# Each Gram matrix as half the high part times both parts, plus its own transpose; squares of the distances by a bias column

### Which function is being tuned?

```python
# x: (32, 256, 512), adj: (256, 256) symmetric 0/1 with a full diagonal
def layer0(h, adj):                       # per sample, N = 256 nodes, D = 512
    z_l, z_g, v = h @ W_lang.T, h @ W_grav.T, h @ W_V.T
    zn  = z_l / norm(z_l)
    A_l = maximum(zn @ zn.T, 0) * not_eye
    sq  = sum(z_g * z_g)                  # per row
    d2  = maximum(sq + sq.T - 2 * z_g @ z_g.T, 0)
    A_g = exp(-d2 / (2 * sigma**2)) * not_eye
    K   = w * row_norm(A_l * adj) + (1 - w) * row_norm(A_g * adj)
    return (K @ v) @ W_O.T
x = layernorm(x + layer0(x, adj))
x = layernorm(x + attention(x, L1...))    # leaky scores, softmax, adj as weights, relu
x = layernorm(x + attention(x, L2...))
x = layernorm(x + adj.T @ x + bias)
```

### What does the change do?

`split_product` with three matmuls a block is replaced in the Grams by `half_product` with two: the stationary operand is half the high part, the moved ones are the high and the low part. ScalarE writes `z_h` halved, VectorE makes `z_l` from it, for both pairs; GpSimd does this for V alone. Each product is copied to SBUF by ScalarE (GE, GG), turned by four transposes on TensorE into its bank again (LT, HB), and VectorE adds the turned one to the copy. In GG the copy carries the negated squares as a bias column. The spread of the squares through a bank and its copy `half_sq_bc` are gone, the diagonal of GL is read from SBUF, the Relu before the exponential scales by -2, and the lists of stages are written anew.

```diff
@@ -22,45 +22,45 @@
...
-    GL.0.1 GG.0.0 RB.0.0 GG.0.1 HB.0.0 RB.0.1 ZL.1.0 ZL.1.1 ZL.1.2 HB.0.1 GL.1.0 KT.0.0 ZL.1.3 ZG.1.0 KT.0.1 KV.0.0
...
+    ZG.0.3 GL.0.1 GG.0.0 LT.0.1 RB.0.0 RB.0.1 HB.0.0 GG.0.1 ZL.1.0 ZL.1.1 HB.0.1 ZL.1.2 GL.1.0 KT.0.0 ZL.1.3 LT.1.0
+    ZG.1.0 KT.0.1 GL.1.1 RB.1.0 ZG.1.1 ZG.1.2 KV.0.0 ZG.1.3 LT.1.1 GG.1.0 KV.0.1 HB.1.0 GG.1.1 RB.1.1 V.1.0 HB.1.1
...
@@ -136,10 +136,10 @@
         if kind == "P":
             if early:
                 return a[0] == n
-            return (s in ("ZL", "ZG", "V") and a[0] % 2 == n or s in ("RB", "HB", "KT") and a[0] == n
+            return (s in ("ZL", "ZG", "V") and a[0] % 2 == n or s in ("RB", "KT") and a[0] == n
                     or s == "KV" and a[0] == 1)
         if kind == "G":
-            return s in ("GL", "GG") and a[0] == n or s == "KV" and a[0] == 0 or s == "WO" and a[0] == n
+            return s in ("GL", "LT", "GG", "HB") and a[0] == n or s == "KV" and a[0] == 0 or s == "WO" and a[0] == n
         if kind == "Y":
             return s in ("YA", "YB") or s == ("QK", "QT")[n] or s == "DEN" and n == 0 or early and a[0] == 2 + n
         return s == "WO" and a[0] == 2 + n
@@ -202,7 +202,7 @@
         v_h, v_l = sb("v_h", [P, KD, D], F32R), sb("v_l", [P, KD, D], F32R)
         lang = sb("lang", [P, 2, NT, N])
         grav = sb("grav", [P, 2, NT, N])
-        half_sq_bc = sb("half_sq_bc", [P, 2, N])
+        on_diagonal = sb("on_diagonal", [P, 2, NT, P])
         kt_h, kt_l = sb("kt_h", [P, 2, NT, N], F32R), sb("kt_l", [P, 2, NT, N], F32R)
         xt_in_late = sb("xt_in_late", [P, 2, D], over="kt_h")
         z_whole, v_whole = sb("z_whole", [P, KD, D], over="z_l"), sb("v_whole", [P, KD, D], over="v_l")
@@ -322,7 +322,7 @@
 
         def pooled(kind, pair):
 
-            return not first(pair)
+            return kind == "V" and not first(pair)
 
         def half_of(stage, which):
 
@@ -421,6 +421,13 @@
                     for a, b in ((sh, mh), (sh, ml), (sl, mh)):
                         last = pe.matmul(outap, a, b, start=start and m == 0, stop=stop and m == n - 1)
                         m += 1
+                return last
+
+            def half_product(outap, parts):
+
+                for k, (half, moved_half, moved_low) in enumerate(parts):
+                    pe.matmul(outap, half, moved_half, start=k == 0, stop=False)
+                    last = pe.matmul(outap, half, moved_low, start=False, stop=k == KD - 1)
                 return last
 
             def take(b, pair, key):
@@ -526,9 +533,7 @@
                     m = slice(h * N, (h + 1) * N)
                     for j in range(NT):
                         c = slice(h * N + j * P, h * N + (j + 1) * P)
-                        mm = split_product(b.t[:, j * N:(j + 1) * N],
-                                           [(z_h[:, k, c], z_l[:, k, c], z_h[:, k, m], z_l[:, k, m]) for k in range(KD)],
-                                           True, True)
+                        mm = half_product(b.t[:, j * N:(j + 1) * N], [(z_h[:, k, c], z_h[:, k, m], z_l[:, k, m]) for k in range(KD)])
                     mm.then_inc(b.full, 1)
                 return do
 
@@ -545,14 +550,19 @@
                     mm = spread(pb[h].t[:, j * P:(j + 1) * P], cols[:, h, R, j:j + 1])
                 mm.then_inc(pb[h].full, 1)
 
-            def hb(pair, h):
-                take(pb[h], pair, ("HB", h))
-                if first(pair):
-                    pe.wait_ge(small_in, 16 * SMALL_LOADS)
-                pe.wait_ge(grav_hsq.sem, grav_hsq.after(pair, ("GG", h)))
-                for j in range(NT):
-                    mm = spread(pb[h].t[:, j * P:(j + 1) * P], cols[:, h, HSQ, j:j + 1])
-                mm.then_inc(pb[h].full, 1)
+            def turned(key, t):
+                def do(pair, h):
+                    b = gb[h]
+                    half = {"LT": "GL", "HB": "GG"}[key]
+                    take(b, pair, (key, h))
+                    if first(pair):
+                        pe.wait_ge(small_in, 16 * SMALL_LOADS)
+                    pe.wait_ge(b.free, b.read(pair, (half, h)))
+                    for mt in range(NT):
+                        for j in range(NT):
+                            mm = pe.transpose(b.t[:, mt * N + j * P:mt * N + (j + 1) * P], t[:, h, j, mt * P:(mt + 1) * P], ident[:])
+                    mm.then_inc(b.full, 1)
+                return do
 
             def kt(pair, h):
                 take(pb[h], pair, ("KT", h))
@@ -646,7 +656,7 @@
 
             schedule("PE", {"WO": fold, "ZL": project("ZL", wl_h, wl_l), "ZG": project("ZG", wg_h, wg_l),
                             "V": project("V", wv_h, wv_l), "GL": gram("GL", "ZL"), "GG": gram("GG", "ZG"), "RB": rb,
-                            "HB": hb, "KT": kt, "KV": kv, "YA": half_of(y, "YA"), "YB": half_of(y, "YB"),
+                            "LT": turned("LT", lang), "HB": turned("HB", grav), "KT": kt, "KV": kv, "YA": half_of(y, "YA"), "YB": half_of(y, "YB"),
                             "QK": qk_rows, "QT": k_rows, "U": apply, "DEN": den, "L3": l3})
 
         @block.scalar
@@ -701,7 +711,7 @@
                         bv = (gb, pb)[e // 2][1]
                         act.wait_ge(bv.full, bv.filled(pair - 1, ("KV", e // 2)))
                     to, whole = z_part(dst, b, kind, pair, e)
-                    nc.scalar.activation(to, whole, ACT.Copy).then_inc(proj_hi.sem, 1)
+                    nc.scalar.activation(to, whole, ACT.Copy, scale=1.0 if kind == "V" else 0.5).then_inc(proj_hi.sem, 1)
                     if pooled(kind, pair):
 
                         to, whole = z_part(dst_whole, b, kind, pair, e)
@@ -714,14 +724,25 @@
                 act_own.link(act, nc.scalar.activation(cols[:, h, LNS, :], cols[:, h, SS, :], ACT.Ln))
                 nc.scalar.activation(cols[:, h, R, :], cols[:, h, LNS, :], ACT.Exp, scale=-0.5).then_inc(lang_r.sem, 1)
 
-            def hb(pair, h):
-                act.wait_ge(pb[h].full, pb[h].filled(pair, ("HB", h)))
-                nc.scalar.activation(half_sq_bc[:, h, :], pb[h].t[:, 0:N], ACT.Copy).then_inc(pb[h].free, 1)
+            def ge(pair, h):
+                b = gb[h]
+                act.wait_ge(b.full, b.filled(pair, ("GL", h)))
+                if not first(pair):
+
+                    act.wait_ge(pb[h].full, pb[h].filled(pair - 1, ("KT", h)))
+                nc.scalar.activation(lang[:, h, :, :], b.t[:].rearrange("p (t n) -> p t n", t=NT), ACT.Copy).then_inc(b.free, 1)
+
+            def gg(pair, h):
+                b = gb[h]
+                act.wait_ge(grav_hsq.sem, grav_hsq.after(pair, ("GG", h)))
+                for j in range(NT):
+                    ins = nc.scalar.activation(grav[:, h, j, :], b.t[:, j * N:(j + 1) * N], ACT.Identity, bias=cols[:, h, HSQ, j:j + 1])
+                ins.then_inc(b.free, 1)
 
             def grav_exp(pair, h):
 
-                act.wait_ge(gb[h].free, gb[h].read(pair, ("GG", h)))
-                act_own.link(act, nc.scalar.activation(grav[:, h, :, :], grav[:, h, :, :], ACT.Relu, scale=-1.0))
+                act.wait_ge(gb[h].free, gb[h].read(pair, ("HB", h)))
+                act_own.link(act, nc.scalar.activation(grav[:, h, :, :], grav[:, h, :, :], ACT.Relu, scale=-2.0))
                 nc.scalar.activation(grav[:, h, :, :], grav[:, h, :, :], ACT.Exp, scale=neg_inv_s2[:, 0:1]).then_inc(grav_e.sem, 1)
 
             def kt(pair, h):
@@ -815,7 +836,7 @@
 
             schedule("ACT", {"WL": split_wl, "WS": split_wov, "WG": split_wg, "WO": fold, "SM": constants,
                              "XT": xt_split, "ZL": project("ZL", z_h, z_whole), "ZG": project("ZG", z_h, z_whole),
-                             "V": project("V", v_h, v_whole), "GL": gl, "HB": hb, "HE": grav_exp, "KT": kt, "KV": kv,
+                             "V": project("V", v_h, v_whole), "GL": gl, "GE": ge, "GG": gg, "HE": grav_exp, "KT": kt, "KV": kv,
                              "KVN": kvn, "YA": half_of(y, "YA"), "YB": half_of(y, "YB"), "QK": factor_cols,
                              "TB": k_copy, "DEN": den, "XB": bias_residual, "STA": sta, "NRM": nrm,
                              "L3": l3, "L3N": l3n})
@@ -851,7 +872,7 @@
                     nc.vector.tensor_tensor(a2[:], offdiag[:], offdiag[:], mult)
                     for j in range(NT):
                         d = offdiag[:, j, j * P:(j + 1) * P]
-                        own = lang[:, 0, j, 0:P]
+                        own = on_diagonal[:, 0, j, :]
                         dve_own.link(dve, nc.vector.tensor_scalar(own, ident[:], -1.0, 1.0, mult, add))
                         dve_own.link(dve, nc.vector.tensor_tensor(d, d, own, mult))
                 else:
@@ -868,28 +889,31 @@
                     dve.wait_ge(proj_hi.sem, proj_hi.after(pair, (kind, e)))
                     to, whole = z_part(dst_l, b, kind, pair, e)
                     part, _ = z_part(dst_h, b, kind, pair, e)
-                    nc.vector.tensor_tensor(to, whole, f32(part), sub).then_inc(b.free, 1)
```

(90 more changed lines are left out.)

4 lines of the change are left out of this document (removed).

### Where does the old version spend its time?

The page is one execution under the profiler, slowest core; times in us unless marked ns, Lnnn a source line. Parts: engine busy times, 40 slices in busy tenths (PEclk is TensorE's granted clock), DMA queues, the critical chain, the costliest instruction groups (busy, mean ns, idle before and its releaser), DMA issues.

```text
span 245.3 us, 3263 instructions; the slowest of 8 cores (244.2 to 245.3 us)
## 1 busy us (share of the span) xinstructions
PE 232.1 (95%) x1114; PEld 170.6 (70%) x1114; DVE 155.0 (63%) x394; ACT 110.9 (45%) x251; POOL 77.0 (31%) x60
## 2 busy tenths in 40 slices
PE   7899999999899999999999999999999999998960
PEld 6578899899899999998886676565544854443320
DVE  0164675231757750687753885698378959988992
ACT  2557412213246332335657466544565538417342
POOL 0575000004422062401245005616051517743540
PEclk9999999999999999999999999999999999999996
DMA  5994810000200000000015000000000000002016
GB/s 121 359 309 164 225 34 0 3 0 25 66 0 3 0 0 3 0 0 4 0 42 172 0 3 0 0 1 1 0 0 3 1 0 0 0 0 86 4 73 183
DMA packets 6608, 11.55 MB, mean 47 GB/s; under 512 B 1216, under 2 KB 1856, under 8 KB 6592
## 3 DMA queue, kind: packets, MB, share of 16 engines
q1 hardware_dynamic: 6592, 11.35, 15.2%
HBM read 9.25 MB, written 2.10 MB: 46 GB/s over the span
## 4 chain that ended last, share of the span: by engine, by line
PE 83%; DVE 8%; DMA 3%; issue 2%; ACT 1%; SPq 0%; DVEq 0%
PE bank_p L422 25%; PE bank_g L422 13%; PE bank_y L593 11%; PE bank_u L619 10%; PE bank_g L619 6%; PE bank_p L619 4%; DMA att<-in_w_l 3%; PE bank_y L629 3%; PE bank_u L422 2%; PE bank_y L537 2%; PE bank_u L637 1%; DVE x_late L1040 1%; DVE att L1001 1%; DVE stats L1042 1%; PE bank_p L462 1%
## 5 line engine op out<-in xcount | busy, mean ns | idle before, releaser
L619 PE MATMUL bank_u<-att,y_out 128*128 128x512 f32 x64 | 28.8, 592 | 0.0
L1070 POOL TENSOR_TENSOR den_sum<-att 128x512 f32<-128x512 f32 x8 | 11.0, 1379 | 51.6 <-DVE att L1001 51.6
L1001 DVE TENSOR_SCALAR att<-k_exp,ab 128x512 f32<-128x512 f32 x32 | 19.5, 661 | 9.8 <-ACT k_exp L781 8.8
L704 ACT ACTIVATE z_h<-bank_p 128x512 fp32r<-128x512 f32 x14 | 8.2, 596 | 30.3 <-PE bank_p L422 19.4
L1092 POOL TENSOR_TENSOR xt_l<-xt_in,xt_h 128x512 fp32r<-128x512 f32 x6 | 7.7, 1289 | 44.7 <-ACT xt_h L685 44.6
L619 PEld LDWEIGHTS bank_u<-att,y_out 128*128 128x128 f32 x64 | 11.7, 190 | 12.8 <-issue 11.7
L1083 POOL TENSOR_TENSOR z_l<-z_whole,z_h 128x512 fp32r<-128x512 f32 x8 | 10.4, 1307 | 26.2 <-ACT z_whole L708 26.2
L422 PE MATMUL bank_g<-z_h 128*128 128x256 f32 x64 | 18.4, 288 | 0.0
L422 PE MATMUL bank_g<-z_h,z_l 128*128 128x256 f32 x64 | 18.1, 283 | 0.0
L422 PE MATMUL bank_g<-z_l,z_h 128*128 128x256 f32 x64 | 18.1, 282 | 0.0
L422 PE MATMUL bank_p<-xt_l,wg_h 128*128 128x256 f32 x64 | 17.8, 278 | 0.0
(11 more groups left out here) (192 smaller groups left out, 606.7 us busy)
## 6 DMA issues: line engine op xcount, KB each, us to landing
xt_in<-in_xt SPq DMA_DIRECT2D x6, 256.0 KB, 6.8
att<-in_w_l SPq DMA_DIRECT2D x4, 256.0 KB, 8.0
x<-in_w_o SPq DMA_DIRECT2D x4, 256.0 KB, 6.0
x<-in_w_v SPq DMA_DIRECT2D x4, 256.0 KB, 8.5
wg_stage<-in_w_g SPq DMA_DIRECT2D x4, 256.0 KB, 7.0
x<-in_xn SPq DMA_DIRECT2D x2, 512.0 KB, 4.9
x_late<-in_xn SPq DMA_DIRECT2D x2, 512.0 KB, 6.9
out<-x SPq DMA_DIRECT2D x4, 256.0 KB, 2.7
```

Of the source, the lines that this page charges most:

```text
L619: mm = pe.matmul(b.t[:], y_out[pair][:, h, i, y_cols(layer, ot)], att[n][:, i, :], start=i == 0, stop=i == KD - 1)
L704: nc.scalar.activation(to, whole, ACT.Copy).then_inc(proj_hi.sem, 1)
L1001: nc.vector.tensor_scalar(att[n][:, i, :], k_exp[n][:], ab[:, pair, h, 0, i:i + 1], ab[:, pair, h, 1, i:i + 1], mult, vmax).then_inc(att_v ...
L1070: pool_own.link(pool, nc.gpsimd.tensor_tensor(den_sum[n][:], att[n][:, 0, :], att[n][:, 1, :], ALU.add))
```

### How long did it take before?

| | |
|---|---|
| time, median of 2 | 247.39 us (247.24 to 247.54) |
| the profiled execution's own time, span of its slowest core | 247.19 us, 245.3 us |
| busy: TensorE / VectorE / ScalarE / GpSimd | 232.1 (95%) / 155.0 (63%) / 110.9 (45%) / 77.0 us (31%) |
| stretch 52 to 72 us, busy TensorE / VectorE / ScalarE / GpSimd | 19.09 / 9.86 / 5.63 / 5.12 of 20 us |
| stretch 72 to 92 us | 20.00 / 12.96 / 8.84 / 6.49 of 20 us |
| stretch 92 to 112 us | 20.00 / 10.57 / 6.50 / 3.88 of 20 us |
| granted TensorE clock, all cores | 0.987 to 0.994 of full speed |
| low part of a 128x512 bank on VectorE, of the same in SBUF on GpSimd | 0.69 us, 1.31 us |

### What was expected?

TensorE was taken to bound the kernel: 247.4 us, less 5.1 net on TensorE, plus 0.4 for waits and 0.4 for VectorE's added work, gave 243.1 us, range 240.9 to 245.4.

### What happened to the run time?

The kernel now needs 1.5% less time.

With the change the kernel takes 0.9847 times what it took before, 95% interval 0.9822 to 0.9873: by 247.6 us about 3.8 us less (3.1 to 4.4), a gain of 1.5%. The medians are 244.20 against 247.61 us; the profiled execution of the changed kernel took 242.96 us. The forecast was 243.1 us.

The account below looks back on a forecast made before the run.

Parts of the forecast that it names:

- 5.1 us less on TensorE: Net TensorE saving: 7.7 us of matmuls and 0.8 us of spread stages removed, 3.4 us of transposes added.
- 0.8 us more in waits and allowance: Added to the sum: 0.4 us more waiting in the first pair and 0.4 us for VectorE's extra work.
- the forecast 7.7 us: Grams: 64 third matmuls removed, following one another every 0.12 us, come off TensorE's time.
- 3.4 us for transposes: Behind the eight Grams: a group of four transposes each, 0.43 us with the longer matmul behind it.
- 0.8 us for four spreads: Four stages spreading the squares go, each with two small f32 transposes put at 0.2 us.
- The wait at the distances: First pair, turned distances: Gram, diagonal, two biased copies and handovers take 2.2 us; 0.9 us covered, 1.3 us stay.
- the 0.9 us that were to go: First pair: TensorE waits of 0.65 and 0.25 us around the spread of the squares vanish with that stage.
- all groups but one to be covered by other work: Transpose groups outside the first pair's turned distances have a projection, value product or another Gram ahead of them.
- that allowance: 0.4 us added to the time for VectorE's extra low parts and additions.
- VectorE's room: VectorE, busy about half of 92 to 112 us, takes some 8 us more; 0.4 us allowed for it.

### Why was the prediction right?

**The size.** The forecast was 243.1 us, by a sum of 5.1 us less on TensorE and 0.8 us more in waits and allowance, 4.3 us in all. Measured were a ratio of 0.9847 (about 3.8 us, 3.1 to 4.4) and 4.2 us in the stretch of the trace that the change touches (79.4 to 75.3 us, median of eight cores). On core 3, where the stretch is 4.0 us shorter, this is 5.0 us less on TensorE and 1.0 us more in pauses. The total came out right; several of its terms were off, as told below, and offset each other, which is luck.

**The main cause.** TensorE sets the time of this stretch, and the change takes a third of the matmuls out of the Grams. With the third matmul put back into the changed kernel, and nothing else, the stretch grew from 75.3 to 82.3 us, beyond the 79.3 to 80.3 us of the kernel before: this alone turns the change from a gain into a loss. In the trace 192 matmuls of the Grams take 23.3 us and 128 take 15.6 us, which is the forecast 7.7 us; 7.1 us of them reach the end of the stretch.

**What the change adds.** Forecast were 3.4 us for transposes less 0.8 us for four spreads, 2.6 us. Measured are 3.04 us for 32 transposes, 0.54 us less in spreads (1.55 to 1.01 us), and some 0.2 us for longer matmuls: ten of them stand behind transposes in the changed kernel and eight in the kernel before, at 0.08 us each, as some groups follow one another directly. That makes 2.7 us. The forecast had a matmul for each of the eight groups (0.6 us) and 0.2 us for a stage of spreads that took 0.14. All of the change but its third matmul made the stretch 3.1 us longer, waits included.
The Trainium skill, "TensorE: Matmul & The Clock Gate", Part 4: PE-mode transpose, gives about 275 ns for one 128x128 bf16 transpose within a kernel. The trace agrees as to the duration of one, 272 ns here in f32. A group of four in a row, however, holds the engine for 0.36 us, 0.09 us each, and the sum goes by this. By the page's figure 32 transposes would have been an estimated 8.8 us, more than the matmuls give.

**The wait at the distances: right in its cause, wrong in its place and in two of its sizes.** The forecast said that the chain from the distances' Gram over the diagonal and two biased copies takes 2.2 us, that TensorE meets it at the turned distances, and that it stays idle 1.3 us of it, in the place of 0.9 us.
- The chain is 1.9 us long: the Gram's last matmul starts at 60.91 and hands over to the next at 61.03 us, and the transposes of the distances start at 62.96. The diagonal took 0.7 us and the copies 0.84 us as forecast, the three handovers 0.20, 0.04 and 0.14 us and not 0.2 each.
- The wait recorded is 0.74 us, and it stands one stage earlier, at the spread of the second sample's norms, for a bank that VectorE frees with a low part. With the two stages swapped it is 1.11 us at the distances, and the time is the same (0.9852 and 0.9847 of the kernel before). So both chains end together, and neither stage's place is the cause.
- Of the 0.9 us that were to go, most cores had 0.25. In the kernel before only three of eight cores show the other part, 0.65 to 0.81 us. The forecast took the slowest core's row for a property of the kernel.

**What the forecast lacked: a second new pause.** TensorE reaches the first two projections of the second pair sooner. On three cores it finds the last low part of its input, on GpSimd, not ready, a recorded wait of 0.33 to 0.58 us. On the other five it comes 0.3 us too soon for a bank that VectorE frees, and these are the five on which GpSimd holds up a small VectorE product ahead of that (1.0 us instead of 0.2). Either pause goes when the third matmul is put back. The forecast held all groups but one to be covered by other work, and allowed 0.4 us for what it had not seen; that allowance and the overrated 0.9 us cover this by chance.

**VectorE's room.** Eight more low parts and four additions, some 8 us, were forecast to cost TensorE at most that allowance. Within the stretch VectorE is busy 45.96 of 75.20 us after and 41.69 of 80.10 us before, 4.3 us more on the two slowest cores and not 8: additions of 0.7 us took the place of the longer subtractions of the spread squares (0.9 us), and fewer of VectorE's operations are drawn out beside GpSimd's (1.9 us less on these two cores). With the eight low parts given back to GpSimd, and the whole copies that it needs to ScalarE, the stretch grew by 1.0 us, about half of it behind one of these copies. So the new division costs nothing there, and in these lists it helps.

**What the forecast did not see at all: the lists are part of the gain.** It counted dropped matmuls as time, wherever they stand. With the third matmul dropped from the kernel before and its lists kept, the time fell by 1.1% only (ratio 0.9886, 0.9841 to 0.9930), and the stretch by 3.7 us for 7.7 us of work. VectorE's norms, diagonals and low parts then end after the Grams that used to cover them, with new waits of 0.89, 1.01 and 0.40 us, the middle one longer on five of the eight cores (1.55 to 1.96 us). Two small products of VectorE ahead of the first two waits are held up by GpSimd there, by 0.6 and 0.9 us, so how much the order by itself costs is not separated from this. On the slowest core TensorE's clock fell to half for 3.4 us besides, some 1.5 us of that kernel's time. The changed kernel brings new lists. TensorE's pauses (starts later than the usual pitch, added up) are 1.6 to 1.9 us by core, against 0.6 to 1.5 us in the kernel before, where the old lists with two matmuls came to 4.0 us or more, and so it bears some 3 us of transposes and spreads and still comes out level or ahead. Whether each single shift in the lists was needed was not tried.

### What carries over to other kernels?

On an engine that never rests, count an instruction by its distance to the next start, not by its duration, and the sum of what is dropped and added comes out to some tenths of a microsecond. Then look at what the shorter piece used to cover: waits that it hid come back (with the old lists over 3 of 7.7 us), so the order of the work has to move with it. Before a wait goes into a sum, look at it on every core, and at what would have come next had it been absent; the releaser that the trace names can stand in front of another chain that ends at the same moment.
